# A two-layer recurrent kernel: c by a scan of three terms, a new order of gates and banks, first layer nine steps ahead

## The diff under test

The gate halves get the order i0 g0 i1 g1 o0 f0 o1 f1 and six banks. ScalarE takes the tanh of i and g of a half in one instruction and that of f in another (two more tanhs a step). `make_u` computes (1 + i) g into the third of three addends of each element; `make_c` is a `tensor_tensor_scan` over 24 elements a partition, whose factors are 0, tanh f, 1 and whose addends are c/2, c/2, u; it replaces the second half of the old `terms` and the old update. `keep_c` writes c/2 twice for both halves, after the step. On TensorE, PE starts a step with four groups of products before it waits for half 1 of h, the sums of i and g of half 0 are complete after six groups, those of f0 after eight, f1 after twelve, then o. The copies of the input's sums are three, not two. `make_y` moves into the next step; the transpose of `x_sums` stands last in the third step of each group. The first layer is nine steps ahead, so its input products come in the fourth step of a group and not in the first, and the LSTM's input products are spread over three steps (4, 6 and 6 of 16 blocks of columns) where they were in two (8 and 8). `x1` has three ring slots.

```diff
-HALF0, HALF1 = "ifg", "ifgoo"
-IFG = 3
-IFG0, IFG1, OUT0, OUT1 = range(4)
-BLOCKS = (IFG, IFG, 1, 1)
-FIRST = (0, IFG, 2 * IFG, 2 * IFG + 1)
-
-GATE_RUNS = ((0, 2, 0.5), (2, 3, 1.0), (3, 5, 0.5), (5, 6, 1.0), (6, 8, 0.5))
-G_BLOCKS = (2, 5)
+ORDER = ("i0", "g0", "i1", "g1", "o0", "f0", "o1", "f1")
+I, G, O, F_ = ([ORDER.index(f"{gate}{k}") for k in range(2)] for gate in "igof")
+
+PLACE = ((0, 0), (0, BATCH), (1, 0), (1, BATCH), (2, BATCH), (3, 0), (3, BATCH), (5, 0))
+BANKS = 6
+GATE_BANKS = (0, 1, 2, 3, 5)
+IG_BANKS, FO_BANKS = slice(0, 2), slice(2, 4)
+C_BANKS = slice(4, 6)
+
+GATE_RUNS = ((0, 1, 0.5), (1, 2, 1.0), (2, 3, 0.5), (3, 4, 1.0), (4, 8, 0.5))
 
 SUM_SCALE = 0.25
 SPLITS = 3
 RING = 2
-LEAD = 2 * PHASES
-EARLY = 2
+X1_RING = 3
+LEAD = 2 * PHASES + 1
+LEAD_GROUPS = 3
+
+BIASED = 2 * PHASES
+TERMS = 3
...
+        factors = [sbuf(f"factors{k}", [128, BATCH, TERMS]) for k in range(HALVES)]
+        addends = sbuf("addends", [128, HALVES, BATCH, TERMS])
...
+        gate_acc = ctx.enter_context(nc.psum_tensor("gate_acc", [128, BANKS, 512], fp32))
+        sums_c = gate_acc[:, C_BANKS, 64:64 + TERMS * BATCH].rearrange("q k (c n) -> q k c n", n=TERMS)
+        new_c = [sums_c[:, k, :, TERMS - 1] for k in range(HALVES)]
+        tanh_c = [gate_acc[:, C_BANKS.start + k, 128:128 + BATCH] for k in range(HALVES)]
         rnn_z = sbuf("rnn_turned", [128, F])[:]
...
-            def gate_tanh(k, t):
-                act.wait_ge(gate_sums_ready[k], t + 1)
-                nc.scalar.activation(gates[k][:, 0:IFG], gate_acc[:, IFG0 + k, 0:IFG * BATCH], TANH, scale=SUM_SCALE) \
-                    .then_inc(gates_ready[k], 1)
+            def ig_tanh(k, t):
+                act.wait_ge(ig_sums_ready[k], t + 1)
+                nc.scalar.activation(tanh_ig[k][:], gate_acc[:, k, 0:2 * BATCH], TANH, scale=SUM_SCALE) \
+                    .then_inc(ig_ready[k], 1)
+
+            def f_tanh(k, t):
+                act.wait_ge(f_sums_ready[k], t + 1)
+                nc.scalar.activation(factors[k][:, :, 1], sums_of(F_[k]), TANH, scale=SUM_SCALE).then_inc(f_ready[k], 1)
 
             def out_tanh(k, t):
                 act.wait_ge(o_sums_ready[k], t + 1)
-                nc.scalar.activation(tanh_o[:, k], gate_acc[:, OUT0 + k, 0:BATCH], TANH, scale=SUM_SCALE)
+                return nc.scalar.activation(tanh_o[:, k], sums_of(O[k]), TANH, scale=SUM_SCALE)
 
             def c_tanh(k, t):
                 act.wait_ge(c_ready[k], t + 1)
@@ -253,11 +278,13 @@
             for s in range(LEAD):
                 rnn_tanh(s)
             for t in range(T):
-                gate_tanh(0, t)
-                gate_tanh(1, t)
+                ig_tanh(0, t)
+                f_tanh(0, t)
+                ig_tanh(1, t)
+                f_tanh(1, t)
                 out_tanh(0, t)
                 c_tanh(0, t)
-                out_tanh(1, t)
+                out_tanh(1, t).then_inc(o_ready, 1)
                 c_tanh(1, t)
                 rnn_tanh(t + LEAD)
...
+            def put(banks, first, t):
+
+                count = banks.stop - banks.start
+                part = x_sums[:, LANES * first:LANES * (first + 2 * count)] \
+                    .rearrange("q (b n c) -> q b n c", b=count, c=LANES)
+                return nc.vector.tensor_copy(gate_acc[:, banks, 0:2 * BATCH].rearrange("q b (n c) -> q b n c", c=BATCH),
+                                             part[:, :, :, cols(t)])
+
+            def put_ig(t):
 
                 dve.wait_ge(x_sums_ready, t // PHASES + 1)
-                part = x_sums[:, 0:2 * IFG * LANES].rearrange("q (k n c) -> q k n c", k=HALVES, c=LANES)
-                return nc.vector.tensor_copy(gate_acc[:, IFG0:IFG0 + HALVES, 0:IFG * BATCH]
-                                             .rearrange("q k (n c) -> q k n c", c=BATCH), part[:, :, :, cols(t)])
-
-            def put_o(t):
-
-                dve.wait_ge(x_sums_ready, t // PHASES + 1)
-                part = x_sums[:, 2 * IFG * LANES:].rearrange("q (k c) -> q k c", c=LANES)
-                nc.vector.tensor_copy(gate_acc[:, OUT0:OUT0 + HALVES, 0:BATCH], part[:, :, cols(t)]) \
-                    .then_inc(o_put, 1)
-
-            def make_terms(k, t):
-                dve.wait_ge(gates_ready[k], t + 1)
+                put(IG_BANKS, I[0], t).then_inc(ig_put, 1)
+
+            def put_fo(t):
+
+
+                dve.wait_ge(o_ready, t)
+                put(FO_BANKS, G[1], t).then_inc(fo_put, 1)
+
+            def put_f1(t):
+
+                dve.wait_ge(c_kept, t)
+                nc.vector.tensor_copy(sums_of(F_[1]), x_sums[:, LANES * F_[1]:LANES * F_[1] + LANES][:, cols(t)]) \
+                    .then_inc(f1_put, 1)
+
+            def make_u(k, t):
+                dve.wait_ge(ig_ready[k], t + 1)
+                nc.vector.scalar_tensor_tensor(out=addends[:, k, :, TERMS - 1], in0=tanh_ig[k][:, 0], scalar=1.0,
+                                               in1=tanh_ig[k][:, 1],
+                                               op0=ALU.add, op1=ALU.mult).then_inc(u_ready[k], 1)
+
+            def make_c(k, t):
+                dve.wait_ge(u_ready[k], t + 1)
+                dve.wait_ge(f_ready[k], t + 1)
                 if t > 0:
-                    dve.wait_ge(c_kept[k], t)
-                nc.vector.scalar_tensor_tensor(out=terms[k][:], in0=gates[k][:, 0:2], scalar=1.0,
-                                               in1=gates[k][:, 2:4],
-                                               op0=ALU.add, op1=ALU.mult).then_inc(terms_ready[k], 1)
-
-            def update(k, out):
-                return nc.vector.scalar_tensor_tensor(out=out, in0=terms[k][:, 1], scalar=0.5,
-                                                      in1=terms[k][:, 0], op0=ALU.mult, op1=ALU.add)
-
-            def make_c(k, t):
-                dve.wait_ge(terms_ready[k], t + 1)
-                update(k, new_c[k]).then_inc(c_ready[k], 1)
+                    dve.wait_ge(c_kept, t)
+                nc.vector.tensor_tensor_scan(sums_c[:, k].rearrange("q c n -> q (c n)"),
+                                             factors[k][:].rearrange("q c n -> q (c n)"),
+                                             addends[:, k].rearrange("q c n -> q (c n)"), 0.0,
+                                             ALU.mult, ALU.add).then_inc(c_ready[k], 1)
+
+            def keep_c(t):
+
+                for k in range(HALVES):
+                    dve.wait_ge(c_ready[k], t + 1)
+                nc.vector.tensor_scalar(addends[:, :, :, 0:2],
+                                        sums_c[:, :, :, TERMS - 1:].broadcast_to([128, HALVES, BATCH, 2]), 0.5, None,
+                                        ALU.mult).then_inc(c_kept, 1)
...
             for t in range(T):
-                if t % PHASES == PHASES - 1 and t + 1 < T:
-                    turn_x_sums(t // PHASES + 1)
-                make_terms(0, t)
+                make_u(0, t)
+                if t > 0:
+                    make_y(t - 1)
                 make_c(0, t)
-                make_terms(1, t)
+                make_u(1, t)
                 if t + 1 < T:
-                    put_ifg(t + 1)
+                    put_ig(t + 1)
                 make_c(1, t)
                 make_h(0, t)
-                if t % PHASES > 0:
-                    rnn_turn(t + LEAD)
+                if t + 1 < T:
+                    put_fo(t + 1)
                 make_h(1, t)
-                if t % PHASES == 0:
-                    rnn_turn(t + LEAD)
+                rnn_turn(t + LEAD)
+                keep_c(t)
                 if t + 1 < T:
-                    put_o(t + 1)
-                for k in range(HALVES):
-                    update(k, gates[k][:, IFG]).then_inc(c_kept[k], 1)
-                make_y(t)
+                    put_f1(t + 1)
+                if t % PHASES == PHASES - 2 and t + PHASES < T:
+                    turn_x_sums(t // PHASES + 1)
+            make_y(T - 1)
...
                 if group_x is not None:
                     if s > 0:
                         pe.wait_ge(rnn_z_turned, s_reg)
-                    if s >= LEAD:
+                    if s >= BIASED:
                         rnn_bias()
-                    rnn_input(group_x, start=s < LEAD)
+                    rnn_input(group_x, start=s < BIASED)
...
+            def lstm_input(stationary, k, first=0, end=GATES * F // LANES):
+
+                blocks = slice(LANES * first, LANES * end)
+                return turned(x_acc[:, blocks], stationary[:, k], lambda j: lstm_wx[:, k, j, blocks])
...
             def lstm_step(t, p):
                 pe.wait_ge(lstm_h_ready[0], t + 1)
-                lstm_products(p, 0, IFG0, 0, IFG)
-                lstm_products(p, 0, IFG1, 0, EARLY)
+                lstm_product(p, 0, I[0], G[0])
+                pe.wait_ge(fo_put, t + 1)
+                lstm_product(p, 0, F_[0], I[1])
 
                 pe.wait_ge(lstm_h_ready[1], t + 1)
-                lstm_products(p, 1, IFG0, 0, IFG).then_inc(gate_sums_ready[0], 1)
```

(132 more changed lines are left out.)

12 lines of the change are left out of this document (5 added, 7 removed).

## The program it belongs to

```python
def _L0_cond_ref(x, h0, Wx, Wh, b):          # first layer, a tanh RNN
    xW_t = jnp.swapaxes(jnp.einsum('ntd,dh->nth', x, Wx) + b, 0, 1)
    def step(prev_h, xw):
        next_h = jnp.tanh(prev_h @ Wh + xw)
        return (next_h, next_h)
    _, h_t = jax.lax.scan(step, h0, xW_t)
    return jnp.swapaxes(h_t, 0, 1)

def _L1_cond_ref(x, h0, Wx, Wh, b):          # second layer, an LSTM; c starts at 0
    xz = jnp.einsum('ntd,dk->ntk', x, Wx) + b
    def step(carry, xz_t):
        prev_h, prev_c = carry
        ai, af, ao, ag = jnp.split(xz_t + prev_h @ Wh, 4, axis=1)
        i, f, o, g = sigmoid(ai), sigmoid(af), sigmoid(ao), jnp.tanh(ag)
        next_c = f * prev_c + i * g
        next_h = o * jnp.tanh(next_c)
        return ((next_h, next_c), next_h)
    ...
x = x + _L0_cond_ref(x, cond_1024, ...)      # x is 8 x 256 steps x 256, fp32; cond is 8 x 256
x = x + _L1_cond_ref(x, cond_1024, ...)
return x
```

## The kernel as it stood

| what | value |
|---|---|
| time, median of 3 runs | 507.85 us (507.12 to 508.86) |
| the profiled execution: its own time, its span | 508.6 us, 506.8 us |
| PE busy | 474.1 us (94%), mean granted clock 0.979 |
| DVE busy | 379.8 us (75%) |
| ACT busy | 300.4 us (59%) |
| chain that ended last | PE 84%, DVE 8%, ACT 3%, issue 3% |
| L450 PE, products with `lstm_h` | 334.8 us busy, 22.9 us idle before them, 17.3 of it on DVE `lstm_h` L335 |
| L321 DVE `terms` | 512 x 175 ns |
| L326 DVE `bank` (c) | 512 x 175 ns |
| L307 DVE `gate_acc<-x_sums` | 256 x 204 ns |

### Its profile

One profiled execution on the slowest core, in us unless ns is written; L12 is line 12 of the kernel. 1 busy time (PEld: TensorE's weight loads), 2 busy tenths in 40 slices (PEclk: granted clock), 3 DMA queues, 4 the chain that ended last, 5 costly groups with the idle time before them and its releaser, 6 DMA issues.

```text
span 506.8 us, 87083 instructions
## 1 busy us (share of the span) xinstructions
PE 474.1 (94%) x39640; PEld 408.8 (81%) x39640; DVE 379.8 (75%) x3180; ACT 300.4 (59%) x1810; POOL 58.6 (12%) x261
## 2 busy tenths in 40 slices
PE   7489999999999999999999999999999999999997
PEld 3378888888888888888888888888888888888886
DVE  5247778777777777777777887777777777777776
ACT  3236666666666666666666666666666656666655
POOL 2001111111111111111111111111111111111100
PEclk9759999999999999999999999999999999999999
DMA  8200000000000000000000000000000000000000
GB/s 268 118 10 11 16 14 11 17 16 12 14 17 13 11 17 14 11 17 16 12 14 17 14 11 17 16 9 16 17 11 14 17 14 12 16 17 11 13 17 11
DMA packets 29180, 11.62 MB, mean 23 GB/s; under 512 B 28208, under 2 KB 28480, under 8 KB 28736
## 3 DMA queue, kind: packets, MB, share of 16 engines
q1 hardware_dynamic: 28824, 11.06, 8.3%
q10 hardware_dynamic: 296, 0.01, 0.0%
HBM read 6.86 MB, written 2.10 MB: 18 GB/s over the span
## 4 chain that ended last, share of the span: by engine, by line
PE 84%; DVE 8%; issue 3%; ACT 3%; DMA 1%; SPq 0%; ACTq 0%; DVEq 0%
PE gate_acc L450 56%; PE rnn_acc L408 15%; PE x_acc L408 12%; ACT gates L241 3%; DVE terms L321 2%; DVE gate_acc L307 2%; DVE lstm_h L335 1%; DVE bank L326 1%; DMA b_parts<-b_split 1%; DMA biases<-biases_dram 1%; DVE rnn_turned L286 0%; SPq L156 0%; DVE biases L361 0%; DVE b_split L359 0%; ACT rnn_h L235 0%
## 5 line engine op out<-in xcount | busy, mean ns | idle before, releaser
L450 PEld LDWEIGHTS gate_acc<-lstm_h,lstm_wh 128*32 128x32 f32 x32768 | 313.0, 110 | 77.9 <-DVE lstm_h L335 70.1
L450 PE MATMUL gate_acc<-lstm_h,lstm_wh 128*32 128x8 f32 x32768 | 334.8, 179 | 22.9 <-DVE lstm_h L335 17.3
L241 ACT ACTIVATE gates<-gate_acc 128x24 f32<-128x24 f32 x512 | 97.8, 191 | 125.3 <-PE gate_acc L450 92.9
L321 DVE SCALAR_TENSOR_TENSOR terms<-gates 128x16 f32<-128x16 f32 x512 | 89.5, 175 | 93.1 <-ACT gates L241 87.1
L408 PE MATMUL rnn_acc<-rnn_wh,rnn_h 128*8 128x64 f32 (+3 forms) x4224 | 112.3, 224 | 3.0 <-ACT rnn_h L235 2.9
L202 POOL TENSOR_TENSOR x<-x_down,rnn_h 128x16 f32<-128x16 f32 x256 | 57.3, 224 | 431.1 <-DVE y_down L343 321.5
L326 DVE SCALAR_TENSOR_TENSOR bank<-terms 128x8 f32<-128x8 f32 x512 | 89.6, 175 | 9.1
L250 ACT ACTIVATE bank<-bank 128x8 f32<-128x8 f32 x512 | 83.0, 162 | 16.8 <-DVE bank L326 2.0
L335 DVE SCALAR_TENSOR_TENSOR lstm_h<-tanh_o,bank 128x8 f32<-128x8 f32 x512 | 83.3, 163 | 8.8 <-ACT bank L250 0.7
L246 ACT ACTIVATE tanh_o<-gate_acc 128x8 f32<-128x8 f32 x512 | 89.6, 175 | 0.1
L232 ACT ACTIVATE rnn_h<-rnn_turned 128x16 f32<-128x16 f32 x256 | 55.3, 216 | 50.8 <-DVE rnn_turned L286 32.1
(11 more groups left out here) (32 smaller groups left out, 72.7 us busy)
## 6 DMA issues: line engine op xcount, KB each, us to landing
x_mm<-x_dram SPq DMA_DIRECT2D x65, 32.0 KB, 1.7
x_mm<-x SPq DMA_DIRECT2D x64, 32.0 KB, 1.7
y_dram<-y_down SPq DMA_DIRECT2D x64, 32.0 KB, 1.5
x_down<-x_dram SPq DMA_DIRECT2D x1, 1888.0 KB, 7.4
lstm_wx<-lstm_wx_dram SPq DMA_DIRECT2D x1, 1024.0 KB, 7.4
lstm_wh<-lstm_wh_dram SPq DMA_DIRECT2D x1, 1024.0 KB, 9.3
rnn_wx<-rnn_wx_dram SPq DMA_DIRECT2D x1, 256.0 KB, 3.0
rnn_wh<-rnn_wh_dram SPq DMA_DIRECT2D x1, 256.0 KB, 3.3
```

Source lines behind the costliest of these rows:

```text
L241: nc.scalar.activation(gates[k][:, 0:IFG], gate_acc[:, IFG0 + k, 0:IFG * BATCH], TANH, scale=SUM_SCALE) \
L321: nc.vector.scalar_tensor_tensor(out=terms[k][:], in0=gates[k][:, 0:2], scalar=1.0, in1=gates[k][:, 2:4], op0=ALU.add, op1=ALU.mult).then_ ...
L450: last = nc.tensor.matmul(gate_acc[LANES * j:LANES * j + LANES, b, BATCH * i:BATCH * i + BATCH], lstm_wh[:, k, j, LANES * n:LANES * n + LA ...
```

## Timing with the edit

The kernel now needs 37.2% more time.

| kernel | time, median us | beside the kernel before, median us | ratio, 95% interval |
|---|---|---|---|
| changed | 697.68 (693.34 to 700.32, 4 runs) | 508.33 | 1.372 (1.364 to 1.380) |

The account below looks back on a forecast made before the run. The chain through half 0 of h was taken to bound each step, with little room on PE. Four steps of 1.80 + 1.72 + 1.72 + 1.90 = 7.14 us save 12 us, less about 1 us: 497 us, range 484 to 509.

Parts of the forecast that it names:

- The step that failed: On PE: first-layer input moved to the fourth step, some `x_acc` products to the first, keeping PE just under 1.71 us, except perhaps the first step (1.8).
- The strongest way to the other side: VectorE's serial tail makes PE wait for f1 every step and the scan is slow: 0.05 us more a step, 521 us; slower 0.17.
- The scan: In `make_c`, ahead of tanh of c: a scan of 24 elements takes back some 0.04 us, an estimate.
- The gain of 0.10 to 0.14 us a step: Chain through half 0: tanh of c starts earlier with `terms` out of the path of f, giving a period of 1.71 us.
- the 0.09 of the forecast: On ScalarE, working in order: tanh of c comes about 0.09 us behind tanh o0, at 1.32 where it was 1.42.
- The fourth step: The 0.44 us transpose stands behind `keep_c` and the third copy, delaying u and c by about 0.2 us: step 1.90 us.
- 12 us of forecast gain: Whole loop: four steps take 7.14 us where they took 7.32, 0.18 x 64; one more first-layer step ahead adds about 1 us.

## Review

### Why the prediction was wrong

**The main cause: an operand asked for before its load could land.** The changed kernel took 697.7 us for 508.3 because TensorE waited 1.58 us in each group's first step for the copy of `x1_mm`, 101 us in all, and ran at half clock for nearly four tenths of its time (mean granted clock 0.807). The load stands on SyncE's queue behind the store of the last group; with that one load issued a step earlier and nothing else changed the kernel took 512.5 us. The split by runs: 697.7 less 629.1 (TensorE kept busy in the wait) is 69 us of clock; 629.1 less 512.5 is 117 us of wait; 4 us are left.

**The step that failed.** The prediction said that moving a part of the `x_acc` products to the first step "keeps PE just under" the step's length, 1.8 us. It weighed the products only and never asked when their operand arrives. The page and the timeline of before had it: the load goes when y of the last step is made and its store issued, 1.03 us into the first step (252.77, where that step begins at 251.74), and takes 1.7 us to land; the kernel before asked for it in the second step only. In the kernel before, with only this use moved to the first step, the load was issued 1.02 us into that step, TensorE waited for it there, and the time went to 584.1 us. In the changed kernel, with this use put back into the second step and its load as late as ever, the time was 530.5 us. The change also moved y into the next step, in front of the same store: in the changed kernel, putting y back alone gave 611.7 us (one run). With both in the kernel the granted clock fell to 0.807, where it was 0.971 and 0.957 in those two.

**The strongest way to the other side** was placed at 521 us and on VectorE (h1, the first layer's turn, `keep_c` and the third copy make TensorE wait for f1, and the scan is slow). It was the wrong one: on top of the early load, with f1 copied ahead of turn and `keep_c` and c kept in SBUF, the kernel took 511.2 us for 512.5, and the products of a step took as long. The scan was sized well: forecast 0.04 us over the old 0.175, measured 0.217.

**The gain of 0.10 to 0.14 us a step** was right in direction and too large. With the load early, the second and third steps of a group take 1.79 and 1.80 us where they took 1.81 and 1.83, and the forecast said 1.72. The tanhs of one such step:

```profile
250.44 1.36 PE L505 MATMUL gate_acc<-lstm_h,lstm_wh 128*32 128x8 f32 x128
...
251.10 0.18 ACT L264 ACTIVATE tanh_ig<-gate_acc 128x16 f32<-128x16 f32 x1
251.26 0.18 ACT L269 ACTIVATE factors<-gate_acc 128x8 f32<-128x8 f32 x1
...
251.42 0.18 ACT L264 ACTIVATE tanh_ig<-gate_acc 128x16 f32<-128x16 f32 x1
...
251.58 0.18 ACT L269 ACTIVATE factors<-gate_acc 128x8 f32<-128x8 f32 x1
...
251.74 0.18 ACT L273 ACTIVATE tanh_o<-gate_acc 128x8 f32<-128x8 f32 x1
251.81 0.17 ACT L277 ACTIVATE gate_acc<-gate_acc 128x8 f32<-128x8 f32 x1
```

Tanh of c (251.81) does follow 0.07 us behind tanh o0 (251.74), about the 0.09 of the forecast, but tanh o0 starts 1.30 us into the step and not 1.23. The prediction carried TensorE's old pace over to the new order; sixteen groups of products take 1.21 us where they took 1.13, and the last product that o0 needs, that of the fourteenth group, starts 1.01 us into the step where it started 0.96 (medians). That is most of the 0.07. A rival was not tried: the change puts two more tanhs ahead of o0, and the five of them start 0.16 us apart in every step at full clock, so ScalarE may set a part of this pace.

**The fourth step** was forecast at 1.90 us, for the transpose. It took 1.98. With the transpose out of the way of u it still took 1.99, so the transpose alone does not explain it. TensorE itself comes late there: the first layer's input products now stand in that step, and the loop's turn behind them. Which of the two it is was not tried.

Four steps come to 7.40 us by their medians, not 7.14, and the kernel before has 7.40 as well by the same medians; the prediction had 7.32, four times a step of 1.83. What is won in the first three steps (0.09, 0.02 and 0.03 us) is lost in the fourth (0.14). Some steps are longer than the median: from the first to the last product with `lstm_h` the kernel with the early load takes 490.9 us and the kernel before 486.6, and this stretch begins 0.5 us later, behind one more step of the first layer. So 12 us of forecast gain became 4 us of loss, once the wait is taken out.

### What to carry to other kernels

When work is moved to an earlier place, list its operands and follow each back to the instruction that issues its load, through everything that stands ahead of it on that queue. A transfer behind a store that waits for a late result is as late as that result. And an idle stretch of TensorE that comes back in every turn of a loop can cost once more through its clock: fill it for a trial, and what the time falls by is the clock's share.

### What the runs showed of the hardware

How much the clock takes back is not in proportion to the wait. In the kernel before with the use moved forward, TensorE's weight loads waited 1.0 us a group for the DMA (63.5 us over 64 groups) and the mean granted clock was 0.971; in the changed kernel with y put back, 1.5 us (95.0) and 0.957; in the changed kernel, 1.8 us (116.5) and 0.807. Between the last two the time differs by 86 us, of which 24 are the longer first steps: the last third of a microsecond of wait cost some 60 us through the clock. These are three kernels with one profile each, so this is no curve, and other differences between them may count.

Eight matmuls of zeros in each group, of 512 columns of data each and on 32 columns of the array (`128*32` in their row), were enough to hold the clock at 0.989.
